# Hop 3 as a product with a stored matrix of edge counts, in place of gathering rows

**Profile.** How to read it: one execution, slowest core, us unless ns; L and a number is a source line. 1 busy time by engine, 2 the same in 40 slices (tenths; PEclk the granted TensorE clock), 3 DMA queues, 4 the chain that set the end, 5 groups by cost and what they waited for, 6 DMA issues and landing times.

```text
span 3323.2 us, 37661 instructions
## 1 busy us (share of the span) xinstructions
PE 2556.7 (77%) x13236; PEld 1989.8 (60%) x13236; DVE 1132.8 (34%) x3257; ACT 439.0 (13%) x933; POOL 1611.2 (48%) x1694
## 2 busy tenths in 40 slices
PE   4567677766666666996666767978888889899999
PEld 2345555555555665785555655557777775666666
DVE  7743333352222226245334334013222230421122
ACT  0201111110000002323111002310000002222322
POOL 0077777747777770104777775037777760000000
PEclk9988999977777777998987787999999999989999
DMA  2133333333333330103333332147777760000001
GB/s 94 43 98 104 105 105 105 105 109 105 106 106 105 106 101 4 29 1 121 105 106 105 101 106 77 38 148 209 209 209 209 209 180 0 19 1 19 10 10 39
DMA packets 117907, 312.39 MB, mean 94 GB/s; under 512 B 28061, under 2 KB 45461, under 8 KB 117385
## 3 DMA queue, kind: packets, MB, share of 16 engines
q0 software_dynamic: 94048, 275.10, 28.4%
q1 hardware_dynamic: 23721, 35.49, 3.1%
HBM read 290.90 MB, written 19.58 MB: 93 GB/s over the span
## 4 chain that ended last, share of the span: by engine, by line
PE 44%; DMA 30%; issue 11%; POOL 9%; DVE 5%; ACT 1%; DVEq 0%; POOLq 0%; SPq 0%; ACTq 0%
DMA rows<-table,src_i 22%; PE ps L421 15%; PE ps L858 14%; POOL rows L387 8%; DMA NN<-table,src_i 7%; PE ps L927 4%; PE ps L755 3%; PE ps L766 3%; PE ps L889 1%; DVE onehot L512 1%; PE ps L721 1%; POOL NN L387 1%; PE ps L784 1%; PE ps L656 1%; PE ps L921 1%
## 5 line engine op out<-in xcount | busy, mean ns | idle before, releaser
L387 POOL DMA_INDIRECT rows<-table,src_i x1352 | 1297.7, 960 | 907.3 <-issue 728.5
L421 PE MATMUL ps<-onehot,rows 128*128 128x128 f32 x5824 | 969.9, 321 | 541.4 <-DMA rows<-table,src_i 471.7
L421 PEld LDWEIGHTS ps<-onehot,rows 128*128 128x128 f32 x5824 | 869.5, 228 | 740.9 <-issue 414.3
L528 DVE TENSOR_TENSOR AS<-AS,ps 128x256 f32 (+1 forms) x208 | 101.7, 489 | 1399.6 <-PE ps L421 1399.6
L512 DVE TENSOR_SCALAR onehot<-iota_w,rel,wgt 128x128 f32<-128x128 f32 x1696 | 459.3, 366 | 4.9 <-DVE iota_w L550 3.1
L421 PE MATMUL ps<-onehot,NN 128*128 128x128 f32 x2496 | 316.2, 281 | 76.3 <-DMA NN<-table,src_i 64.4
L421 PEld LDWEIGHTS ps<-onehot,NN 128*128 128x128 f32 x2496 | 291.8, 192 | 100.6 <-issue 76.1
L387 POOL DMA_INDIRECT NN<-table,src_i x312 | 296.4, 950 | 95.0 <-issue 49.0
L858 PE MATMUL ps<-AS,WA 128*128 128x400 f32 (+1 forms) x768 | 253.4, 492 | 3.3 <-DVEq L1515 1.8
L858 PE MATMUL ps<-NN,WA 128*128 128x400 f32 (+1 forms) x640 | 215.2, 497 | 0.0
L858 PEld LDWEIGHTS ps<-AS,WA 128*128 128x128 f32 x768 | 145.9, 190 | 109.2 <-issue 2.0
(11 more groups left out here) (268 smaller groups left out, 1656.0 us busy)
## 6 DMA issues: line engine op xcount, KB each, us to landing
rows<-table,src_i POOLq DMA_INDIRECT x1352, 2.7
table<-NN SPq DMA_DIRECT2D x10, 640.0 KB, 3.3
table<-rows SPq DMA_DIRECT2D x6, 1024.0 KB, 4.2
NN<-table,src_i POOLq DMA_INDIRECT x312, 3.6
WA<-in_experts SPq DMA_DIRECT2D x6, 768.0 KB, 4.3
X<-in_x SPq DMA_DIRECT2D x1, 3072.0 KB
out<-X SPq DMA_DIRECT2D x4, 640.0 KB
table<-AS SPq DMA_DIRECT2D x1, 1920.0 KB, 7.3
```

Of the source, the lines that this page charges most:

```text
L387: nc.gpsimd.indirect_dma_start(slot_of(h, j, k), None, table[h - 1][:, :], bass.IndirectOffsetOnAxis(index, 0)).then_inc(gathered[h - 1][( ...
L421: mm = nc.tensor.matmul(EDGE[j % 2][:, c * P:(c + 1) * P], row[:, c * P:(c + 1) * P], onehot[:, j % 2 * U + k, :], start=(k == 0 and c == ...
L528: nc.vector.tensor_tensor(win, win, EDGE[j][:, 0:nch * P].rearrange("p (c n) -> p c n", n=P), ALU.add).then_inc(added[h], 1)
```

**Starting point.**

| | us |
|---|---|
| median of three runs (3326.86 to 3330.16) | 3327.16 |
| profiled execution, its own time | 3324.94 |
| profiled execution, first to last instruction (span) | 3323.2 |
| first to last gather issue of hop 1, 2, 3, 4 (start times) | 530.1, 519.9, 525.4, 520.6 |

**Task.**

```
# layer 0, graph part: two hops with edge weights
for _ in range(2):
    msg = segment_sum(norm[:, None] * h[src], dst)
    h = 0.5 * msg + 0.5 * x
# layer 1, graph part: two hops without weights
agg = segment_sum(h[src], dst)                  # hop 3: 256 features
h = relu(relu(((1 + eps1) * h + agg) @ W1a + b1a) @ W1b + b1b)
agg = segment_sum(h[src], dst)                  # hop 4: 512 features
out = relu(((1 + eps2) * h + agg) @ W2a + b2a) @ W2b + b2b
# layer 1, attention beside it, from the same normalised rows
q, k, v = (rmsnorm(x) @ w_qkv) ...; out = rmsnorm(softmax(q) @ (softmax(k).T @ v) @ w_out + b_out)
```

**Change tried.** Hop 3 no longer gathers. During hops 1 and 2 the kernel builds a matrix of edge counts, source by destination, in bfloat16, in eight slabs of 408 destination columns; each slab holds [128, 25, 408] counts and is written to HBM. In hop 3 the slabs are read back in 40 pieces (five source tiles by 408 columns) and multiplied.

- Building: two columns of edges make a "sub" (208 of them, 26 to a slab). DVE writes for each column a one-hot of 500 cells (25 source tiles by 20 destinations, `cells`) and a one-hot of 128 (the source inside its tile, `sources_in`); PE multiplies the two (`build_tile`), which counts the sub's edges in a bank of PSUM; DVE adds the 500 counts into the slab at the sub's offset (`add_cells`). Three subs stand in each of nine rounds of every twelve, from round 2 (`subs_of`). Before a slab's first sub DVE zeroes it. SP stores a slab when its 26 subs are added.
- Before hop 1's third round the subs' offsets are worked out on DVE (`spread_subs`, `cell_numbers`), and a flag is set that sends hop 3 through the old gathers if a sub spans more than 20 destinations, a slab more than 408, or a node has over 256 edges (`choose_path`, `general_i`).
- Hop 3: the float32 rows are split into three bfloat16 parts (ACT the first, DVE and POOL the others, `leading_part`, `split_rows`). PE multiplies each part of each tile with its piece: 40 pieces x 2 chunks x 5 tiles x 3 parts = 1200 products of 408 columns (`dense_products`). DVE adds a slab's sums to `AT` (`dense_sums`). The attention's steps stand between the pieces instead of between the rounds.
- `w1b` is loaded when all pieces are used; ACT's squares of the attention's output follow the last attention step, which stands beside the last piece.

The core of the diff:

```
+SUBS = C // 2
+SUBW = 20
+CELLS = T * SUBW
+SLABS = 8
+SLAB_SUBS = SUBS // SLABS
+SLABW = 408
+PIECES = SLABS * GROUPS
+CELL_RING = 4
...
+        def subs_of(h, r):
+            b, i = divmod(r - 2, 12)
+            if not 0 <= b < SLABS // 2 or i >= -(-SLAB_SUBS // 3):
+                return []
+            first = (b + (SLABS // 2 if h == 2 else 0)) * SLAB_SUBS
+            return list(range(first + 3 * i, first + min(3 * i + 3, SLAB_SUBS)))
...
@@ sync @@
+            def store_slab(b):
+                sp.wait_ge(slab_added, (b + 1) * SLAB_SUBS)
+                load(sp, adjacency[b], slab, slab_stored)
...
-            load(sp, WA[:, 1024:3072], a["w1b"], w1_loaded)
+            sp.wait_ge(slab_stored, 16 * SLABS)
+            for i in range(4):
+                load_piece(i)
...
+            for i in range(4, PIECES):
+                sp.wait_ge(piece_used, i - 3)
+                load_piece(i)
+            sp.wait_ge(piece_used, PIECES)
+            load(sp, WA[:, 1024:3072], a["w1b"], w1_loaded)
...
@@ gpsimd @@
-            gather_pass(pool, 3)
+            pool.wait_ge(table_written[2], 16 * TABLE_DMAS[2])
+            pool.wait_ge(norm_asked, 1)
+            pool.wait_ge(nt_ready, 3 * T)
+            for t in range(T):
+                pool.wait_ge(rest_ready, t + 1)
+                nc.gpsimd.tensor_copy(both16[:, t, 0, :], remainder[:, t % 3, :]).then_inc(mid_ready, 1)
+            gather_general(pool, 3)
...
@@ tensor @@
+            def build_tile(h, s, j):
+                if j == 0:
...
+                    if s >= 2:
+                        pe.wait_ge(slab_added, s - 1)
+                n = 2 * s + j
+                pe.wait_ge(cells_ready, 2 * n + 2)
+                nc.tensor.matmul(build_bank(s)[:, 0:CELLS], sources_in[:, n % CELL_RING, :], cells[:, n % CELL_RING, :],
+                                 start=(j == 0), stop=(j == 1)).then_inc(built, 1)
...
+                        if k >= 2 and (k - 2) // 2 < len(subs_of(h, r)):
+                            build_tile(h, subs_of(h, r)[(k - 2) // 2], k % 2)
...
-            product_pass(pe, 2, beside_hop2)
+            product_pass(pe, 2, with_build(2, beside_hop2))
...
+            for t in range(T):
+                for c in range(KC):
+                    beside_pieces[t, c].append(lambda t=t, c=c: queries_keys_values(t, c))
+            for t in range(T):
+                beside_pieces[t + 1, 1].append(lambda t=t: turn_queries(t))
+                beside_pieces[T + 10 + t // GROUP, int(t % GROUP > 1)].append(lambda t=t: attention_out(t))
...
+            def dense_products():
+                for i in range(PIECES):
+                    b, q = divmod(i, GROUPS)
+                    pe.wait_ge(piece_loaded[i % 4], 16 * (i // 4 + 1))
+                    if b == 0:
+                        pe.wait_ge(hi_ready, q + 1)
+                        pe.wait_ge(mid_ready, (q + 1) * GROUP)
+                        pe.wait_ge(lo_ready, (q + 1) * GROUP)
+                    for c in range(KC):
+                        if q == 0 and b > 0:
+                            pe.wait_ge(dense_added, KC * (b - 1) + c + 1)
+                        f = slice(c * P, (c + 1) * P)
+                        for n in range(GROUP):
+                            t = q * GROUP + n
+                            for part, rows16 in enumerate((hi16[:, t, f], both16[:, t, 0, f], both16[:, t, 1, f])):
+                                mm = nc.tensor.matmul(EDGE[c][:, 0:SLABW], rows16, pieces[i % 4][:, n, :],
+                                                      start=(t == 0 and part == 0), stop=(t == T - 1 and part == 2))
...
@@ scalar @@
+            def leading_part(g):
+                act.wait_ge(xn_ready, 2 * T + (g + 1) * GROUP)
+                nc.scalar.copy(hi16[:, g * GROUP:(g + 1) * GROUP, :], N[:, g * GROUP:(g + 1) * GROUP, :]).then_inc(hi_ready, 1)
...
@@ vector @@
+            def cells_of(s):
+                for n in (2 * s, 2 * s + 1):
+                    if n >= CELL_RING:
+                        dve.wait_ge(built, n - CELL_RING + 1)
+                    nc.vector.tensor_scalar(cells[:, n % CELL_RING, :], iota500, cell_of[:, n:n + 1], None, ALU.is_equal).then_inc(cells_ready, 1)
+                    nc.vector.tensor_scalar(sources_in[:, n % CELL_RING, :], iota500[:, 0:P], source_in[:, n:n + 1], None,
+                                            ALU.is_equal).then_inc(cells_ready, 1)
+            def add_cells(s):
...
+                dve.wait_ge(built, 2 * s + 2)
...
+                nc.vector.tensor_tensor(part, part, build_bank(s)[:, 0:CELLS].rearrange("p (t n) -> p t n", n=SUBW),
+                                        ALU.add).then_inc(slab_added, 1)
+            def building(h):
+                def mid(r):
+                    subs = subs_of(h, r)
+                    for i, s in enumerate(subs):
...
+                        if i >= 2:
+                            add_cells(subs[i - 2])
+                        cells_of(s)
+                    for s in subs[-2:]:
+                        add_cells(s)
...
-            add_pass(dve, st, 3, beside_hop3)
+            split_rows()
+            dense_sums()
+            add_pass(dve, st, 3, general=True)
```

More of the change, by code:

```diff
@@ L337, in _ @@
                 load(sp, rows_of_table(1, g * GROUP, (g + 1) * GROUP), N[:, g * GROUP:(g + 1) * GROUP, :], table_written[1])
+            for b in range(SLABS // 2, SLABS):
+                store_slab(b)
             sp.wait_ge(pv_full, V_GNN0)
@@ L436, in product_pass @@
             pe.sem_inc(product_done[h], RING[h] * U)
+            if general:
+                pe.wait_ge(ranges_ready, 3)
+                many = pe.value_load(general_i[0:1, 0:1], min_val=1, max_val=T + 1)
+                with pe.If(many > 1):
+                    with pe.Fori(1, many) as w:
+                        window(w - 1)
+                return
             pe.wait_ge(ranges_ready, 2)
@@ L1022, in _, with squares, norms @@
                     transposed_copies(group(g - 4))
+                    leading_part(g - 4)
             transposed_copies(group(GROUPS - 1))
-            def norms(src, n):
-                for t in range(T):
-                    if t:
-                        st.settle()
-                    st.add(nc.scalar.activation(junk, src[:, t, :], ACT.Square, accum_out=rn[:, t:t + 1]))
+            leading_part(GROUPS - 1)
+            def squares(src, tiles, dump):
+                for t in tiles:
+                    st.settle()
+                    st.add(nc.scalar.activation(dump, src[:, t, :], ACT.Square, accum_out=rn[:, t:t + 1]))
+            def norms():
                 st.settle()
                 nc.scalar.activation(rn, rn, ACT.Sqrt).then_inc(norm_asked, 1)
-            act.wait_ge(xn_ready, 3 * T)
-            norms(N, 1)
+            for g in range(GROUPS):
+                squares(N, group(g), junk1)
+            norms()
             act.wait_ge(rn_ready, 1)
@@ L1052, in _ @@
             act.wait_ge(pv_free, V_MIX1)
-            norms(Y, 2)
+            squares(Y, range(T), junk)
+            norms()
             def wide(dst, bias, chunks, then=None):
@@ L1291, in _ @@
             head_products_out()
-            add_pass(dve, st, 2, {2 * t + 2: lambda t=t: accumulate(X, [t]) for t in range(T)})
+            add_pass(dve, st, 2, {2 * t + 2: lambda t=t: accumulate(X, [t]) for t in range(T)}, mid=building(2))
+            dve.wait_ge(slab_stored, 16 * SLABS)
             def softmax(v, part, stat):
@@ new lines, in dense_sums @@
+            def dense_sums():
+                for i in range(PIECES):
+                    beside_pieces.get(i, lambda: None)()
+                    if i % GROUPS < GROUPS - 1:
+                        continue
+                    b = i // GROUPS
+                    base = dve.value_load(slab_base[0:1, b:b + 1], min_val=0, max_val=WIDE - SLABW)
+                    for c in range(KC):
+                        if c == 0:
+                            dve.wait_ge(slab_half, b + 1)
+                        else:
+                            dve.wait_ge(piece_used, i + 1)
+                        if b:
+                            dve.wait_ge(dense_added, KC * (b - 1) + c + 1)
+                        win = AT[:, c, bass.ds(base, SLABW)]
+                        nc.vector.scalar_tensor_tensor(out=win, in0=EDGE[c][:, 0:SLABW], scalar=dense_ok, in1=win,
+                                                       op0=ALU.mult, op1=ALU.add).then_inc(dense_added, 1)
+                dve.wait_ge(dense_added, KC * SLABS)
@@ L1513, in _ @@
             dve.sem_inc(at_ready, 1)
-            add_pass(dve, st, 3, beside_hop3)
+            for g in range(GROUPS):
+                x, n = X[:, g * GROUP:(g + 1) * GROUP, :], N[:, g * GROUP:(g + 1) * GROUP, :]
+                st.add(nc.vector.tensor_tensor(x, x, n, ALU.add))
+            st.settle()
+            split_rows()
+            dense_sums()
+            add_pass(dve, st, 3, general=True)
             dve.sem_inc(at_ready, 1)
```

253 lines of the change are left out of this document (215 added, 38 removed).

**Effect.** The kernel now needs 4.1% less time.

| | before | changed |
|---|---|---|
| median (lowest to highest), us | 3327.85 (3326.86 to 3330.16), 4 runs | 3191.54 (3188.73 to 3194.16), 4 runs |
| profiled execution, first to last instruction | 3323.2 | 3190.7 |

The changed kernel takes 0.9589 of the time before (95% interval 0.9573 to 0.9606): 136 us less, where the prediction said 119 less, 3208, with a range from 3135 to 3285.

What follows compares the result with a forecast made beforehand. Hops were taken as bound by gather issue, 10.0 us per round of eight. Hop 3 -198, hop 1 +65, hop 2 +12, front +1.5 make -119.5: 3324.9 gives 3205, median 2.2 higher, 3208 us; range 3135 to 3285.

Steps and rivals of the forecast that it cites:

- Hop 3 gains 198: Hop 3, from the last normalised rows to the first product behind it, takes 339 us against 537.
- the tail: End of hop 3: squares of the attention's output, formerly hidden, now follow the last piece and cost 10.5 us.
- price of a wide product: Hop 3: a 408-column bfloat16 product takes 0.172 us, 196 in all; rival of dear products, upper bound 0.337, chance 0.04.
- The boundaries: Hop 3, ends of slabs 0 to 4: PE waits for queries' normalisation and slab add, 3.1 us each, 15.5 together.
- Two legs: Building rounds: PE and DVE wait for each other, so legs add: 6.2 and 5.7, 11.9 us in hop 1.
- the lag of 58: Hop 1's end: 13 for offsets, 36 x 1.9 for rounds, 4 x 4.3 for zeroing, less 14 x 2.9 won back.
- I expect the clock to rise with the new work: Hops 1 and 2: PE's granted clock, 0.92 and 0.74 before, rises; hop 1 is then taken as 65 us longer.
- PE's clock stays low: Rival, hops 1 and 2: waiting on DVE drops PE's clock to 1.2 GHz; about 3525 us, or 3255 at earlier clocks.
- The build is hidden: Rival, hops 1 and 2: rounds stay near 10 us, hops stretch under 30 together; 3135 to 3165 us, chance 0.15.
- Compares hold the gathers: Rival, hop 2: each 500-wide compare holds a gather by 0.34 us, 71 in all; near 3279 us, chance 0.04.
- The stores at nothing: Hops 1 and 2: slab stores, 2.6 MB each, four a hop, run beside gathers and cost nothing.
- The flag's rival: Rival, hop 3: the flag sends it through the old gathers, costing over 500 us; chance 0.01.

Runs made afterwards that it cites:

- the cells ahead: Changed kernel with DVE writing each sub's cells two subs ahead, same instructions; ratio 0.9468 to the kernel before, scaled 3151 us, hop 1 541.5 us.
- the plain-cells run: Changed kernel with hop 2's compares replaced by memsets of the same 500 and 128 elements; 3188.9 us in one run, hop 2 520.7 us.
- the sums ahead of the queries: Changed kernel with DVE adding a slab's sums before normalising the same piece's queries in hop 3; ratio 0.9522 to the kernel before, scaled 3169 us.

**Why the prediction came out right.**

1. **Hop 3 gains 198.** Measured, with the tail behind it: 537.3 - 337.7 - 9.6 = 190. The terms: norms and leading parts 19.0 (1582.25 to 1601.21; said 19.1), split 21 (25; DVE alone set it, the lower bound), first queries 4.1 (3.8), the 38 pieces with all between 288 (280.5 for products, side work, boundaries and waits together), the tail 15 (10.5: 5.7 before the wide product and 9.6 in it). The disputed price of a wide product was 0.172, as taken: two parts instead of three moved a piece by 1.72 for its ten products. The Trainium skill (TensorE: Matmul & The Clock Gate, Back-to-back issue gap) gives 0.1725 by its formula for an isolated product at full clock, and says that a stream of weight loads and products goes faster than the formula at many columns (0.131 us at 512). This trace's stream, at 0.172 for 408 columns, agrees with the formula and not with the faster pace.
2. **The boundaries were mis-sized.** The wait was right (17.2 for 15.5), but the lower clock behind each stop was not in the sum: removing the five stops gave 27.8. The term was 12 too small; the pieces with all between came out only 7.5 over their 280.5, so the rest of that sum was some 5 too dear and hid part of the miss. The prediction spoke of the clock in hops 1 and 2 alone; in hop 3 each of the five stops of 3.4 us was followed by such a spell.
3. **Hop 1: the mechanism right, the size too big by 16.** Two legs, one behind the other, is what the cells ahead showed; 11.9 us a round was said, 11.6 measured in rounds 15 to 21 and 13.7 in the first slab. Compares (0.352 and 0.263 on average), slab adds (0.677) and zeroing (4.31) were priced to within about 0.02 us. But the 65 for the legs with offsets and zeroing measured 41, POOL's waits for PE; and the other 8 of the 49 are gathers that take longer, which the prediction took as hidden ("in hop 1 POOL waits anyway"). Two things made the sum too big: 7 were put on the lag for the clock, and the lag of 58 was worked out against rounds of 10.0, yet added to 530.1, which holds some 10 us of lengthened gathers already (416 x (0.973 - 0.948)). From 520 it leads to 578, where 579.4 was measured; that this comes so near is luck in part, since the first slab's rounds were 1.8 longer than priced and the rounds without building, at 5.7 to 6.5 us from one round's add to the next, shorter than 7.1. The group in hop 1 before:

```profile
L387 POOL DMA_INDIRECT rows<-table,src_i x416 | 404.6, 973 | 261.2 <-issue 207.0 <-PE ps L421 54.2
```
4. **"I expect the clock to rise with the new work"** was wrong in hop 1 (0.92 to 0.83) and right in hop 2 (0.74 to 0.80). The rival *PE's clock stays low* thus held in part, in the first slab; its price at the clocks of before (87 in hop 1) was too high. *The build is hidden* (under 30 for both hops) fell: they took 55.6 longer.
5. **Hop 2: wrong cause, so its size is luck.** +12 was for the legs, whose rounds stayed under the gathers' pace; +6.3 came from the rival *Compares hold the gathers*, at a tenth of its price of 71. (By hop 1's terms the legs there come to 4.4 and 4.3, not the 4.9 and 4.5 that stand in the prediction; nothing hangs on it, as both sums are under 10.) The Trainium skill (SBUF — State Buffer, Who interferes with whom) says that DVE operations in a two-port mode, which such compares can enter, and POOL block each other for a whole instruction; the plain-cells run agrees that compares hold gathers, but the cost was 5.7 us over hop 2's 208 pairs of compares, 0.03 for each (up to 0.05 by the other kernels' hop 2).
6. **The stores at nothing** held: hop 2 is 520.8 with stores and without counting. The flag's rival did not come about.
7. **Not foreseen:** 6.3 us between hop 2 and the last normalised rows. Without the counting it is still 287.3 against 282.8, so counting makes at most 2 of it; all eight kernels built on the change read 286.5 to 288.9, so it is no accident of one execution. Most of it, 4.9, stands in the first stretch behind hop 2, here before and after, where the granted clock was 0.70 and 0.66. Its cause was not tried. The front's -2.4 was not looked into either.

```profile
1240.02:1332.60 92.58, 60.28 (x272) 50.96 (x271) 52.09 (x162) 18.38 (x39) 4.82 (x6) 0.70 0.04 12
...
1293.15:1390.60 97.45, 64.48 (x271) 54.20 (x271) 51.98 (x162) 18.37 (x39) 4.97 (x6) 0.66 0.05 12
```

The prediction's miss of 13 us on the trace is the sum of these: 16 and 6 too dear in hops 1 and 2, 4 in the front and 2 elsewhere, against 8 too cheap in hop 3 and 6 behind hop 2. So some 27 us too dear and 14 too cheap partly cancelled: the path was foreseen, but that the total came out this close is luck in part.

**What to carry to other kernels.**

Work that fits by each engine's total can still stretch a loop when two engines hand it to and fro in program order: price a round as the chain from one handover to the same handover in the next, and when that chain is the bound, write the producer's part a step ahead before looking for less work; here that alone gave 38 us of hop 1. Subtract an engine's busy time from the stretch that it paces: what is left tells waits from work that got slower (here 41 us and 8). A stop of 3.4 us on TensorE cost some 2 us more in products at the lower clock behind it here, so an add that frees a bank goes ahead of side work on its engine. And when a stretch is predicted as "old time plus lag", work out the lag against that old time, and not against an ideal pace.

**What the hardware showed that was not expected.**

The first slab of hop 1 ran at 13.7 us a round in three profiles and at 12.0 in two, in kernels whose hop 1 is the same code, with the granted clock at 0.75 and 0.92. With the cells ahead it read 0.97 there. Whether the lower clock makes the rounds longer or PE's longer waits go before the lower clock, no run separates. Only one execution of each kernel was profiled; but the five times of the kernel with the sums ahead of the queries also lie in two groups, 3155.8 and 3159.1 us at a mean clock of 0.906 and 0.909 and 3176.0 to 3179.4 at 0.899 to 0.902, so one kernel seems to show both. How often each comes is not known.
